# Graph network, index stage: one gather of five rows per tile, a sum inside the comparison, edge lists loaded in a branch

### What is the reference?

```python
edge_index = jnp.stack([src, dst])          # sorted by dst
x = _layernorm(x + _L0_gnn_ref(x, edge_index, ...), axis=-1)
x = _layernorm(x + _L1_gnn_ref(x, edge_index, ...), axis=-1)

# L0: graph convolution
msg = h[row] * norm[:, None]
agg = jax.ops.segment_sum(msg, col, num_segments=n)

# L1: attention over edges
h_src = h[row]
edge_weights = sigmoid(relu(concat([h_src, h[col]], axis=1) @ We1 + be1) @ We2 + be2)[:, 0]
aggr = jax.ops.segment_sum(edge_weights[:, None] * h_src, col, num_segments=n)
```

### What does the change do?

Four things are changed. On the host, each row of the edge table becomes five consecutive rows side by side (2560 bytes in place of 512), and one gather for each batch fetches it in place of five. The sum over the comparison is an accumulator output of the comparison itself. The five row numbers shrink to one. And the two edge lists are loaded in clear_tables, inside the branch of the irregular case, in place of the first stage.

```diff
--- before.py
+++ after.py
@@ -324,7 +324,7 @@
         below = m.sb("below", [per, rows])
         base = m.sb("base", [per, batches])
         start = m.sb("start", [per, batches])
-        row_of = m.sb("row_of", [per, batches, WINDOW_ROWS], I32)
+        row_of = m.sb("row_of", [per, batches], I32)
         window = m.sb("window", [per, batches, WINDOW_ROWS, 2 * HALF], I32)
         shape = [per, batches, WINDOW_ROWS, HALF]
         dstw, srcw, inside, after, loop, key = (m.sb(n, [per, batches, WINDOW]) for n in ("dstw", "srcw", "inside", "after", "loop", "key"))
@@ -364,10 +364,9 @@
                           allow_small_or_imprecise_dtypes=True).then_inc(based, 1)
                 pool.wait_ge(started, 1)
                 for b in range(batches):
-                    for r in range(WINDOW_ROWS):
-                        pool.indirect_dma_start(out=window[:, b, r, :], out_offset=None, in_=ends,
-                                                in_offset=bass.IndirectOffsetOnAxis(ap=row_of[:, b, r:r + 1], axis=0)
-                                                ).then_inc(gathered, 16)
+                    pool.indirect_dma_start(out=window[:, b].rearrange("q r e -> q (r e)"), out_offset=None, in_=ends,
+                                            in_offset=bass.IndirectOffsetOnAxis(ap=row_of[:, b:b + 1], axis=0)
+                                            ).then_inc(gathered, 16)
 
             @block.vector
             def _(dve):
@@ -386,15 +385,11 @@
                 do(dve.tensor_reduce(bad[:, 3:4], orderf[:], mybir.AxisListType.X, ALU.add))
 
                 for b in range(batches):
-                    do(dve.tensor_scalar(below[:], head[:], base[:, b:b + 1], None, ALU.is_lt))
-                    do(dve.tensor_reduce(start[:, b:b + 1], below[:], mybir.AxisListType.X, ALU.add))
+                    do(dve.tensor_scalar(below[:], head[:], base[:, b:b + 1], 0.0, ALU.is_lt, ALU.add, accum_out=start[:, b:b + 1]))
                 do(dve.tensor_scalar(start[:], start[:], -1.0, 0.0, ALU.add, ALU.max))
-                for r in range(WINDOW_ROWS):
-                    last = dve.tensor_scalar(row_of[:, :, r], start[:], float(r), None, ALU.add)
-                    chain.mark(last)
-                chain.settle()
+                do(dve.tensor_copy(row_of[:], start[:]))
                 dve.sem_inc(started, 1)
-                dve.wait_ge(gathered, 16 * batches * WINDOW_ROWS)
+                dve.wait_ge(gathered, 16 * batches)
                 split = lambda ap: ap.rearrange("q b (r e) -> q b r e", e=HALF)
                 for b in range(batches):
                     chain.mark(dve.tensor_copy(dstw[:, b].rearrange("q (r e) -> q r e", e=HALF), window[:, b, :, 0:HALF]))
@@ -467,13 +462,13 @@
                 last.then_inc(keys_turned, 1)
 
 
-def clear_tables(nc, k, tables):
+def clear_tables(nc, k, src, dst, tables):
 
     WIDTH = 8 * D
     with ExitStack() as stack:
         m = Memory(nc, stack, "clear")
         zeros = m.sb("zeros", [P, WIDTH])
-        cleared, stored = m.sem("cleared"), m.sem("stored")
+        cleared, stored, loaded = m.sem("cleared"), m.sem("stored"), m.sem("loaded")
         with nc.Block() as block:
             @block.vector
             def _(dve):
@@ -482,6 +477,9 @@
             @block.sync
             def _(sp):
                 with sp.If(k["irregular"]):
+                    for name, ends in (("src", src), ("dst", dst)):
+                        sp.dma_start(k[name][:], ends).then_inc(loaded, 16)
+                    sp.wait_ge(loaded, 32)
                     sp.wait_ge(cleared, 1)
                     stores = 0
                     for table in tables:
@@ -2169,7 +2167,7 @@
             "We2": "L1_gnn_We2", "Wg": "L1_gnn_Wg"}
 
 
-def load_edges(nc, stack, src, dst, chunks, tiles, rows, k):
+def load_edges(nc, stack, chunks, tiles, rows, k):
 
     m = Memory(nc, stack, "k")
     for name in ("src", "dst", "place"):
@@ -2189,11 +2187,9 @@
     with nc.Block() as block:
         @block.sync
         def _(sp):
-            sp.dma_start(k["src"][:], src).then_inc(loaded, 16)
-            sp.dma_start(k["dst"][:], dst).then_inc(loaded, 16)
             for name, row in rows.items():
                 sp.dma_start(k[name][:], row.rearrange("(a f) -> a f", a=1).to_broadcast([P, D])).then_inc(loaded, 16)
-            sp.wait_ge(loaded, 16 * (2 + len(rows)))
+            sp.wait_ge(loaded, 16 * len(rows))
 
         @block.vector
         def _(dve):
@@ -2210,12 +2206,12 @@
     outT, hT = (table(n, [D, padded]) for n in ("outT", "hT"))
     with ExitStack() as stack:
         k = build_constants(nc, Memory(nc, stack, "k0"), weights)
-        load_edges(nc, stack, src, dst, chunks, tiles, rows, k)
+        load_edges(nc, stack, chunks, tiles, rows, k)
         rel_rows, keep_rows = table("rel_rows", [units, WIDE]), table("keep_rows", [tiles, P])
         index_edges(nc, k, ends, heads, line, rel_rows, tiles)
         k["is_regular"] = nc.values_load(k["regular"][0:1, 0:1], min_val=0, max_val=1)
         k["irregular"] = nc.values_load(k["regular"][0:1, 1:2], min_val=0, max_val=1)
-        clear_tables(nc, k, [sums1, sums2, counts])
+        clear_tables(nc, k, src, dst, [sums1, sums2, counts])
         count_edges(nc, k, counts, chunks, padded, tiles)
         degrees(nc, k)
         fold_norm(nc, k)
@@ -2248,7 +2244,8 @@
         arrays[name] = np.ascontiguousarray(ends.reshape(chunks, P).T)
 
     beyond = np.full((WINDOW_ROWS, 2 * HALF), padded, np.int32)
-    arrays["ends"] = np.concatenate([np.hstack([lines["dst"].reshape(-1, HALF), lines["src"].reshape(-1, HALF)]), beyond])
+    ends = np.concatenate([np.hstack([lines["dst"].reshape(-1, HALF), lines["src"].reshape(-1, HALF)]), beyond])
+    arrays["ends"] = np.hstack([ends[r:len(ends) - WINDOW_ROWS + r] for r in range(WINDOW_ROWS)])
     arrays["heads"] = np.ascontiguousarray(lines["dst"][::HALF])
     arrays["line"] = np.stack([lines["dst"], np.append(lines["dst"][1:], lines["dst"][-1:])])
     names = {**MATRICES, **VECTORS}
```

### What did one profiled run look like?

The page is one execution under the profiler, slowest core; times in us unless marked ns, Lnnn a source line. Parts: engine busy times, 40 slices in busy tenths (PEclk is TensorE's granted clock), DMA queues, the critical chain, the costliest instruction groups (busy, mean ns, idle before and its releaser), DMA issues. The chain is left out here.

```text
span 3741.9 us, 87826 instructions
## 1 busy us (share of the span) xinstructions
PE 3127.2 (84%) x19833; PEld 2373.6 (63%) x19833; DVE 3171.7 (85%) x9657; ACT 2686.3 (72%) x5751; POOL 2117.6 (57%) x2203
## 2 busy tenths in 40 slices
PE   0012229999999968999999998999999999999993
PEld 0002216666666647888888886777777777777772
DVE  3879976777777778888888873799999999999997
ACT  0018875666666637888888884588898898898898
POOL 2015547777777737877877874444444444444430
PEclk9999999999999979999999998999999999999996
DMA  2039976787787757888888876577777777777773
GB/s 59 6 127 353 354 276 202 232 231 233 234 231 231 233 179 262 301 297 296 300 298 295 301 259 200 173 226 234 232 232 235 234 230 234 234 231 235 231 219 122
DMA packets 492584, 869.42 MB, mean 232 GB/s; under 512 B 71082, under 2 KB 99256, under 8 KB 492364
## 3 DMA queue, kind: packets, MB, share of 16 engines
q1 hardware_dynamic: 452124, 813.78, 66.5%
q0 software_dynamic: 38752, 53.67, 6.2%
q10 hardware_dynamic: 1600, 0.80, 0.1%
HBM read 584.09 MB, written 309.39 MB: 239 GB/s over the span
## 5 line engine op out<-in xcount | busy, mean ns | idle before, releaser
L1864 POOL DMA_INDIRECT att_rows<-h,att_slot_src x588 | 639.1, 1087 | 721.4 <-DVE att_slot_src L2032 313.5
L1105 POOL DMA_INDIRECT conv_rows<-messages,conv_slot_src x588 | 597.8, 1017 | 201.2 <-issue 177.0
L1192 ACT ACTIVATE conv_own_x<-conv_y_in,k_roots 128x128 f32<-128x128 f32 x784 | 250.4, 390 | 211.0 <-DMA conv_y_in<-messages 210.4
L1991 ACT ACTIVATE att_n1n<-att_n,att_small,att_guess 128x128 f32<-128x128 f32 x784 | 340.6, 487 | 1.1 <-DVE att_scaled L2096 1.0
L2004 ACT ACTIVATE att_out_sb<-att_n,att_small,att_guess 128x128 f32<-128x128 f32 x784 | 339.3, 488 | 0.0
L790 POOL TENSOR_SCALAR msg_rows<-msg_rows,msg_inverse,msg_offset 128x128 f32<-128x128 f32 x196 | 163.9, 848 | 276.1 <-DVE msg_offset L756 276.1
L1468 POOL TENSOR_SCALAR emb_x_out<-emb_mixed,emb_small 128x128 f32<-128x128 f32 x392 | 221.5, 573 | 136.6 <-DVE emb_small L1432 136.6
L1477 POOL TENSOR_TENSOR emb_x_biased<-emb_x_out,k_bt_row 128x512 f32<-128x512 f32 x196 | 248.9, 1270 | 72.5 <-DVE emb_x_out L1441 71.0
L1027 DVE TENSOR_TENSOR conv_hot<-c_lane,k_slot_rel 128x384 f32<-128x384 f32 x196 | 109.4, 558 | 188.5 <-PE conv_sum_ps L212 188.5
L806 PE MATMUL msg_edges<-msg_ones,msg_hot 96*128 96x1 bf16 x588 | 46.9, 172 | 228.4 <-DVE msg_hot L737 228.4
L1383 DVE BATCH_NORM_STATS2 emb_stats<-emb_hidden 128x6 f32<-128x128 f32 x784 | 167.8, 277 | 80.8 <-ACT emb_hidden L1321 80.8
(11 more groups left out here) (217 smaller groups left out, 9696.7 us busy)
## 6 DMA issues: line engine op xcount, KB each, us to landing
msg_rows<-in_x SPq DMA_DIRECT2D x49, 1024.0 KB, 7.5
messages<-msg_rows SPq DMA_DIRECT2D x49, 1024.0 KB
conv_y_in<-messages SPq DMA_DIRECT2D x196, 256.0 KB
conv_scale_in<-scale_rows SPq DMA_DIRECT2D x196, 256.0 KB, 3.6
outT<-conv_o_out SPq DMA_DIRECT2D x196, 256.0 KB
emb_x_in<-in_x SPq DMA_DIRECT2D x196, 256.0 KB
emb_o_in<-outT SPq DMA_DIRECT2D x196, 256.0 KB, 2.9
x<-emb_x_biased SPq DMA_DIRECT2D x196, 256.0 KB
```

The costliest lines, as they stand in the source:

```text
L1105: pool.indirect_dma_start(out=rows[:, s.slot, t, :], out_offset=None, in_=y, in_offset=bass.IndirectOffsetOnAxis(ap=slot_src[:, s.slot, t: ...
L1192: last = act.activation(own_x[:, b, t, :], y_in[:, s.slot, t, :], ACT.Copy, scale=k["roots"][:, 1, bass.ds(s.u * TILES + t, 1)])
L1864: pool.indirect_dma_start(out=rows[:, s.slot, c, :], out_offset=None, in_=h, in_offset=bass.IndirectOffsetOnAxis(ap=slot_src[:, at:at + 1] ...
L1991: last = act.activation(n1n[:, b, t, :], n1[:, s.slot, t, :], ACT.Identity, bias=small[:, c, 4, at:at + 1], scale=guess[:, c, 1, at:at + 1])
```

### How long did it take before?

| | before |
|---|---|
| median of 3 runs | 3746.26 us (3742.07 to 3749.8) |
| the profiled execution, its own time | 3743.65 us |
| its span in the trace | 3741.9 us |
| busy: PE, DVE, ACT, POOL | 84%, 85%, 72%, 57% |
| software DMA queue (gathers) | 53.67 MB, 6.2% of 16 engines' span |
| DMA, whole span | 869.42 MB, 232 GB/s |

### Faster or slower?

The edit saved 1.2% of the run time.

| | before | after |
|---|---|---|
| median | 3747.52 us (4 runs, 3742.07 to 3749.8) | 3699.34 us (4 runs, 3698.26 to 3708.36) |
| the profiled execution, its own time | 3743.65 us | 3708.36 us |
| its span in the trace | 3741.9 us | 3706.7 us |

The ratio is 0.9879, with a 95% interval of 0.9866 to 0.9892: the kernel is 1.2% faster, by 45 us (40 to 50). The two medians lie 48 us apart, inside that interval.

The account below looks back on a forecast made before the run. The prediction took the opening serial chain as the bound, with gather issues, not bytes, setting the gathers' time. Savings of 32.7 + 11 + 0.4 + 2.5 = 46.6 us from 3746.3 gave 3700 us, range 3688 to 3713.

Parts of the forecast that it names:

- a microsecond off the opening chain is one off the end: First 235 us: loads, search, gathers and key work follow one another without overlap, so time taken out there shortens the whole.
- Gathers: Index stage: seven gathers in place of 35, 28 fewer issues of 1.24 us, 34.7 us less, net 32.7 us.
- The 2 us set aside for a later landing: End of the gathers: 2 us allowed for a longer landing, between 34.7 us and the net 32.7 us.
- Search: Seven passes of comparison and sum: with the sum inside the comparison, 11 us less.
- this slower pace: Search: the fused comparison falls to the sum's pace, 1.5 us less a pass, 10 us; taken as likelier.
- the better case: Search: the fused comparison keeps its own pace, 2.6 us less a pass, 18 us.
- Loads: Stretch of 6.1 us ahead of the index: without the two edge lists, 1.2 MB, about 2.5 us less.
- Row numbers: Between search and gathers: one conversion in place of five saves 0.4 us.
- The way to the other side: Gathers: issue grows with its bytes, fivefold or more, 9 us more; fused comparison gains nothing; about 3755 us; slower 0.01.

### Why was the prediction right?

The forecast of 3700 us (from a gain of 46.6 us) met a median of 3699.34 us, and the gain in the chain was 45.42 us. The main cause is the number of gather issues in a chain that nothing overlaps. 28 fewer issues, 1.24 us apart, shortened the stretch from the first gather to the first use of its data from 44.73 to 11.44 us, 33.3 of the 45.4 us. With 35 gathers put back over the very same wide table, and the other changes kept, the stretch was 44.9 us and the kernel took 3739.57 us. With the gather change alone it took 3720.53 us. The kernel before took 3751.52 us beside both.

- That a microsecond off the opening chain is one off the end: right. The messages stage started 45.2 us earlier, and the stages behind it kept their lengths within their scatter of up to 9 us.
- Gathers, 32.7 us forecast: 33.3 us measured. An issue is not paid per byte: it took 0.93 us with 512, 2560 and 5120 bytes at each index. Whether it is paid per gather or per index is not shown, as every gather had 112 indices. The 2 us set aside for a later landing were 1.3 us: from the end of the last issue to the copy 2.84 us passed, and 1.50 us before. The Trainium skill, "DMA: Bandwidth & Descriptors", section "Anatomy of one DMA — SWDGE (gpsimd) path", calls descriptor generation small and puts most of a transfer's fixed cost on its completion. The issues of this trace don't grow with the bytes. But with 35 gathers it was the 1.24 us from issue to issue that set the stretch: each issue began 0.30 us after the one before it ended, while the last gather took 1.50 us from the end of its issue to the copy. So completions overlapped later issues and were not paid 35 times. The queues were 0.17 busy.
- Search, 11 us forecast: 9.88 us. It was the term furthest off. With the sum inside it the comparison slowed from 1.45 us to 2.66 us, the pace of the separate sum (2.60 us), and a second instruction of 0.08 us reads the sum out. The forecast took this slower pace as likelier than a kept one but added 1 us for the better case; the slower case by itself, 10 us, was right. In the kernel before with only this sum changed the search took the same 18.94 us in place of 28.82 us, and the time was 3738.43 us beside 3751.52 us. The Trainium skill, "VectorE: DVE Perf Modes", section "Two Vector instructions with no wait between them", says that an operation with an accumulator output is two instructions, the main one and an accumulator read; the trace shows both.
- Loads, 2.5 us forecast: 1.96 us at the first instruction on the index loads. The index stage's first load was issued 2.29 us earlier (16.21 for 18.50 us), and 0.33 us of that went as its loads took 9.52 us in place of 9.19 us. In the other profiles they took 9.3 to 9.5 us, with and without the edge lists, so this is scatter. No row gave the size of this term, and no kernel had the lists moved alone. But the index stage's first load was issued at 16.09 to 16.31 us in the three profiles without them and at 18.50 to 18.71 us in the three with them.
- Row numbers, 0.4 us forecast: 0.29 us.
- The way to the other side, an issue that grows with its bytes, didn't happen. With ten rows at each index, twice the bytes, the issues still took 0.93 us and the landing moved by 6.9 us. The 3755 us given for that way also leave out the 2.9 us of loads and row numbers that it would have kept; nothing hangs on it.
- The terms erred by +0.6, -1.1, -0.5 and -0.1 us, together 1.2 us. That the median lies within 1 us of the forecast is luck beyond that: the interval of the gain is 10 us wide, the two medians lie 48 us apart where the chain gained 45.42 us, and one execution of the same kernel took 3708.36 us.

### What carries over to other kernels?

Look for stretches in which one engine issues and all others wait: such a stretch is a small share of the span, but all of it is on the path, and a term read there from spacing times count comes out within a microsecond or two. Where gathers by neighbouring indices are limited by their issues (queues 0.17 busy, issues 1.24 us apart), lay the neighbours side by side in the table and fetch them with one index; here it paid down to seven issues, where bytes and issues about balance. Ten rows at an index, half of them unused, already cost 6.9 us. A reduction folded into an elementwise instruction saves the second pass, but count it at the pace of the reduction, as measured here for a comparison with a sum (2.66 us, and 2.60 us for the sum alone).

### What did the runs show of the hardware?

- A gather of 112 indices held GpSimd for 0.93 us (the first of a row of them for 1.17 us) and the next began 0.30 us later, with 512, 2560 or 5120 bytes at each index.
- The comparison of 112x2352 int32 to float took 1.45 us as a plain instruction, and 2.66 us with an accumulator output, plus 0.08 us for the read of the accumulator: 0.62 and 1.13 ns for each of the 2352 elements of a partition.
- With 5120 bytes at each index the gathers kept the queues 0.85 busy and moved 219 GB/s over the stretch, and 292 GB/s at the margin (2.0 MB more for 6.9 us). The Trainium skill, "DMA: Bandwidth & Descriptors", section "Anatomy of one DMA — SWDGE (gpsimd) path", gives 436 GB/s as the slope of a transfer issued from GpSimd; this stretch stayed below it.
- The stages behind the change scatter between executions: convolve took 811.6 to 820.2 us and attend 1461.5 to 1470.1 us in six profiles, while messages took 314.2 to 314.5 us.
